# Last attention stage with two pairs of score banks, four exponential buffers, TensorE's order written out and the weights' casts on GpSimd; first stage's variance in two passes

## What was changed

In stage 1 ScalarE makes the squares once instead of twice; VectorE adds the two tiles, casts the sum to its high part and subtracts for the low part, so the variance takes 2 matmuls instead of 4, and it stands behind `fc(n)` in TensorE's order. In stage 5 there are two pairs of score banks, four buffers of E and two of PT; the second pair of banks also serves the last pair's transposes, and o_ps and ot_ps alternate as output banks. VectorE does all four shifts ahead of the scalings. TensorE's and ScalarE's orders are written out, with 6 + 2 + 4 filler matmuls ahead of the tail in place of the 8 + 2 at the start and the 5 + 3 for each pair. All 12 casts of the weights go from ScalarE to GpSimd.

```diff
@@ stage 1
-        sq_parts, squares_parts = parts("sq", [P, 2, W]), parts("squares", [P, W])
+        sq_parts, squares_parts = parts("sq", [P, W]), parts("squares", [P, W])
...
                     pe.wait_ge((sq_low, sq_high)[part], n + 1)
-                    for m in range(2):
-                        mm = pe.matmul(var_ps[:], ones_r[:], sq_parts[part][:, m], start=(part == 1 and m == 0), stop=(part == 0 and m == 1))
+                    mm = pe.matmul(var_ps[:], ones_r[:], sq_parts[part][:], start=(part == 1), stop=(part == 0))
...
-                variance(n)
                 if n == 0:
                     pe.wait_ge(fc_split, 3)
                 fc(n)
+                variance(n)
...
-                act.activation(sq_parts[1][:], c[:], ACT.Square).then_inc(sq_high, 1)
...
-                split_low(dve, sq_parts[0][:], sq[:], sq_parts[1][:]).then_inc(sq_low, 1)
+                dve.tensor_tensor(sq[:, 0], sq[:, 0], sq[:, 1], ALU.add).then_inc(sq_summed, 1)
+                dve.wait_ge(sq_summed, n + 1)
+                dve.tensor_copy(sq_parts[1][:], sq[:, 0]).then_inc(sq_high, 1)
+                dve.wait_ge(sq_high, n + 1)
+                split_low(dve, sq_parts[0][:], sq[:, 0], sq_parts[1][:]).then_inc(sq_low, 1)
@@ attention_stage
-        E = sb("E", [P, 2, H, S])
-        PT = sb("PT", [P, H // 2, P])
+        E = sb("E", [P, 2 if chunk_count > 1 else BC // 2, H, S])
+        PT = sb("PT", [P, min(2, 3 - BUFS), H // 2, P])
...
+            z = ps("z", (P, 2, W))
+            z0, z1 = z[:, 0], z[:, 1]
+        def score_bank(pr):
+            return s_ps if chunk_count > 1 or pr % 2 == 0 else z
+        def turned_bank(pr):
+            return t_ps if chunk_count > 1 or pr < BC // 2 - 1 else z
+        def out_bank(pr):
+            return o_ps if chunk_count > 1 or pr % 2 == 0 else ot_ps
...
                 for k in range(len(coming.split_names) * coming.PIECES):
+                    coming.split_high(pool.tensor_copy, pool, k)
                     coming.split_low(pool, k)
...
+                elif not LAST and pr > 1:
+                    pe.wait_ge(e_ready, pr - 1)
...
-                if chunk_count == 1:
-                    keep_warm(pe, g, z1[:], 5)
...
-                if chunk_count == 1:
-                    keep_warm(pe, g, z1[:], 3)
@@ TensorE, one chunk (before: keep_warm 8, scores 0, keep_warm 2, scores 1, body)
+                keys.project_v(pe, ot_ps, 1, 0)
+                keep_warm(pe, g, o_ps[:], 6)
+                scores(0, 0, 0)
+                scores(0, 1, 0)
+                keep_warm(pe, g, o_ps[:], 2)
+                scores(0, 2, 0)
+                transposes(0, 0)
+                scores(0, 3, 0)
+                weigh(0, 0, 0)
+                transposes(1, 0)
+                pe.wait_ge(v_copied[1], 4)
+                keep_warm(pe, g, ot_ps[:], 4)
+                transposes(2, 0)
+                weigh(1, 0, 0)
+                transposes(3, 0)
+                turn(0, 0)
+                weigh(2, 0, 0)
+                turn(1, 0)
+                weigh(3, 0, 0)
+                project_half(0)
+                turn(2, 0)
@@ ScalarE, one chunk (the casts of 12 pieces between its steps are gone)
+                keys.copy_v(act, ot_ps, 1, 0, 0)
+                copy_turned(0, 0)
+                exponentials(1, 0)
+                exponentials(2, 0)
+                copy_turned(1, 0)
+                exponentials(3, 0)
+                copy_turned(2, 0)
+                copy_turned(3, 0)
@@ VectorE, one chunk
-                shift(0, 0)
-                shift(1, 0)
+                for pr in range(PAIRS):
+                    shift(pr, 0)
+                for pr in range(PAIRS):
+                    scale(pr, 0)
```

More of the change, by code:

```diff
@@ L232, in conv_mlp_stage @@
         fc_ready, scaled_ready, s_ready, y_ready = sem("fc_ready"), sem("scaled_ready"), sem("s_ready"), sem("y_ready")
+        sq_summed = sem("sq_summed")
         squares_ready, y_var_ready, y_log_ready, rstd_ready, normed = (
@@ L797, in attention_stage @@
         ot_ps = ps("ot_ps")
-        z0 = ps("z0")
-        z1 = router.ps if router else ps("z1")
+        if chunk_count > 1:
+            z0, z1 = ps("z0"), router.ps if router else ps("z1")
+        else:
+            z = ps("z", (P, 2, W))
[6 more added lines that the diff above has]
+            return o_ps if chunk_count > 1 or pr % 2 == 0 else ot_ps
         c_loaded, k_copied, v_ready, v_copied, first_spread = keys.c_loaded, keys.k_copied, keys.v_ready, keys.v_copied, keys.first_spread
@@ L811, in attention_stage @@
         later_ot, HW = s_ps[:, 0], W // 2
+        first_ot = ot_ps if chunk_count > 1 else s_ps[:, 1]
         y_halves = (z0[:, 0:HW], ot_ps[:, 0:HW])
@@ L892, in scores @@
                     pe.wait_ge(first_spread, 2 * pr + 2)
-                if inside(n, -1) or pr:
+                if LAST and (inside(n, -1) or pr):
                     pe.wait_ge(e_ready, n * PAIRS + pr)
+                elif not LAST and pr > 1:
+                    pe.wait_ge(e_ready, pr - 1)
+                s_ps = score_bank(pr)
                 for b in range(2):
@@ L908, in transposes @@
             def transposes(pr, n):
-                if chunk_count == 1:
-                    keep_warm(pe, g, z1[:], 5)
                 pe.wait_ge(exp_ready, n * PAIRS + pr + 1)
-                if inside(n, -1) or pr:
+                if LAST and (inside(n, -1) or pr) or 0 < pr < PAIRS - 1:
                     pe.wait_ge(pt_copied, (n * PAIRS + pr) * 2)
+                t_ps = turned_bank(pr)
                 for half in range(2):
@@ L916, in transposes @@
                         mm = pe.transpose(t_ps[:, half, c * P:(c + 1) * P],
-                                          E[:, pr % 2, half * 8 + 2 * c:half * 8 + 2 * c + 2, :], ident[:])
+                                          E[:, pr % E.shape[1], half * 8 + 2 * c:half * 8 + 2 * c + 2, :], ident[:])
                     mm.then_inc(pt_ready, 1)
             def weigh(pr, n, u):
-                if chunk_count == 1:
-                    keep_warm(pe, g, z1[:], 3)
                 pe.wait_ge(pt_copied, (n * PAIRS + pr) * 2 + 2)
@@ L925, in weigh @@
                     pe.wait_ge(keys.v_whole_copied, 4 * n + 4)
-                if not LAST and pr == 2:
-                    pe.wait_ge(v_copied[1], 4)
-                if inside(n, -1) or pr:
+                if LAST and (inside(n, -1) or pr):
                     pe.wait_ge(o_scaled, n * PAIRS + pr)
+                elif not LAST and pr > 1:
+                    pe.wait_ge(o_scaled, pr - 1)
+                o_ps = out_bank(pr)
                 for hp in range(H // 2):
@@ L933, in weigh @@
                         a, c = divmod(left, 2)
-                        mm = pe.matmul(o_ps[b * S:(b + 1) * S, hp * 2 * DV:(hp + 1) * 2 * DV], PT[:, tile * 4 + b * 2 + c, a * S:(a + 1) * S],
+                        mm = pe.matmul(o_ps[b * S:(b + 1) * S, hp * 2 * DV:(hp + 1) * 2 * DV], PT[:, pr % PT.shape[1], tile * 4 + b * 2 + c, a * S:(a + 1) * S],
                                        Vbd[:, u, 2 * pr + b, hp], start=True, stop=True)
@@ L941, in turn @@
                     pe.wait_ge(ot_copied, n)
-                bank, at = (later_ot, pr - PAIRS // 2) if n == LAST and pr >= PAIRS // 2 else (ot_ps, pr)
+                bank, at = (later_ot, pr - PAIRS // 2) if n == LAST and pr >= PAIRS // 2 else (first_ot, pr)
                 pe.transpose(bank[:, at * P:(at + 1) * P], O[:, pr % 2], ident[:]).then_inc(ot_ready, 1)
@@ L962, in beside @@
                         keys.project_k(pe, z1[:], n + 2, u)
-                if pr == 0 and not LAST:
-                    keys.project_v(pe, z0, 1, u)
                 if pr == 1 and inside(n, 1):
@@ L1014, in _ @@
                 keys.project_out(pe, g["centre"], z0[:])
+                scores(0, 0, 0)
+                keep_warm(pe, g, o_ps[:], 8)
+                scores(0, 1, 0)
+                chunks(body)
+                project_half(0)
             else:
@@ L1050, in copy_half, with copy_turned @@
                 act.wait_ge(ot_ready, LAST * PAIRS + (half + 1) * PAIRS // 2)
-                act.activation(OT[:, half * HW:(half + 1) * HW], (ot_ps[:], later_ot)[half][:, 0:HW], ACT.Identity, bias=bias[:, 2:3]).then_inc(ot_copied, 1)
+                act.activation(OT[:, half * HW:(half + 1) * HW], (first_ot[:, 0:HW], later_ot[:, 0:HW])[half], ACT.Identity, bias=bias[:, 2:3]).then_inc(ot_copied, 1)
             def exponentials(pr, n):
                 act.wait_ge(e_ready, n * PAIRS + pr + 1)
-                act.activation(E[:, pr % 2], E[:, pr % 2], ACT.Exp, scale=DH ** -0.5).then_inc(exp_ready, 1)
+                e = pr % E.shape[1]
+                act.activation(E[:, e], E[:, e], ACT.Exp, scale=DH ** -0.5).then_inc(exp_ready, 1)
+            def copy_turned(pr, n):
+                pair = n * PAIRS + pr
+                t_ps = turned_bank(pr)
+                for half in range(2):
+                    act.wait_ge(pt_ready, pair * 2 + half + 1)
```

(27 more changed lines are left out.)

## The program it belongs to

```python
# first stage: h = conv(x) * silu(gate(x)); normalized over its 256 channels
v = jnp.var(h, axis=-1, keepdims=True)
hn = (h - mean) * rsqrt(v + EPS) * ln_g + ln_b
# second layer's cross attention, post-norm
q, k, v = split_heads(x @ Wq + bq), split_heads(ctx @ Wk + bk), split_heads(ctx @ Wv + bv)
p = softmax(where(mask == 0, -1e9, q @ k.T / sqrt(8)))
x = layernorm(x + (p @ v) @ Wo + bo)
```

## The kernel as it stood

| | before |
|---|---|
| times of 3 runs, us | 596.95, 596.5, 598.88 |
| profiled execution, us | 597.65, its span 595.6 (slowest core; others 586.3 to 593.7) |
| busy: TensorE, VectorE, ScalarE, GpSimd | 548.5 (92%), 379.3 (64%), 327.8 (55%), 221.0 (37%) us |
| stage 1, steady part (28 to 128 us of the span), TensorE busy | 99.87 of 100.00 us |
| stage 5, first matmul to first instruction of stage 6 | 497.99 to 536.65 us |
| stage 5, ScalarE's casts of the weights | 504.66 to 528.28 us |

### Profiler output for the unedited kernel

How to read it: one execution, slowest core, us unless ns; L and a number is a source line. 1 busy time by engine, 2 the same in 40 slices (tenths; PEclk the granted TensorE clock), 3 DMA queues, 4 the chain that set the end, 5 groups by cost and what they waited for, 6 DMA issues and landing times. The chain is left out here.

```text
span 595.6 us, 11573 instructions; the slowest of 8 cores (586.3 to 595.6 us)
## 1 busy us (share of the span) xinstructions
PE 548.5 (92%) x4671; PEld 389.8 (65%) x4671; DVE 379.3 (64%) x705; ACT 327.8 (55%) x538; POOL 221.0 (37%) x218
## 2 busy tenths in 40 slices
PE   4899999997999999998999888898999997988996
PEld 2677777755777777776666553555578874655774
DVE  1545555569778887874487847999766522515554
ACT  3167777687777877775456338000034516656665
POOL 1435766816414333300055253131542100653553
PEclk9899999999999999999999999999999999989999
DMA  8920000001232222200000005000000000200000
GB/s 213 297 83 0 2 1 1 0 1 36 65 63 48 46 42 41 37 2 1 2 0 2 0 23 193 1 0 1 1 2 3 2 3 4 89 2 1 0 2 18
DMA packets 9732, 19.77 MB, mean 33 GB/s; under 512 B 4112, under 2 KB 5904, under 8 KB 8784
## 3 DMA queue, kind: packets, MB, share of 16 engines
q1 hardware_dynamic: 9680, 19.04, 12.0%
HBM read 15.11 MB, written 0.26 MB: 26 GB/s over the span
## 5 line engine op out<-in xcount | busy, mean ns | idle before, releaser
L1130 DVE TENSOR_REDUCE s_top<-s_s_ps 128x16 f32<-128x1024 f32 x36 | 44.1, 1225 | 28.2 <-PE s_s_ps L900 19.7
L727 POOL CAST s_Qbd<-s_Q 32x512 fp32r<-32x512 f32 x56 | 34.0, 607 | 70.0 <-ACT s_Q L685 67.1
L1055 ACT ACTIVATE s_E<-s_E 128x1024 f32<-128x1024 f32 x36 | 38.1, 1058 | 26.5 <-DVE s_E L1132 26.3
L934 PEld LDWEIGHTS s_o_ps<-s_Vbd,s_PT 128*64 128x64 f32 x1152 | 36.5, 138 | 16.1 <-issue 8.8
L1132 DVE TENSOR_TENSOR s_E<-s_s_ps,s_top 128x1024 f32<-128x1024 f32 x36 | 44.1, 1225 | 1.2
L1374 POOL TENSOR_TENSOR s_h<-s_u,s_a 128x512 f32<-128x512 f32 x16 | 20.2, 1285 | 60.2 <-PE s_up_ps L1269 44.6
L900 PE MATMUL s_s_ps<-s_Kbd,s_Qbd 64*128 64x256 f32 x432 | 36.2, 299 | 6.8 <-DVE s_E L1132 4.5
L2442 ACT ACTIVATE s_share<-s_E 128x128 f32<-128x128 f32 (+7 forms) x8 | 5.5, 693 | 66.3 <-DVE s_E L2570 66.3
L1088 ACT COPY s_PT<-s_t_ps 128x512 f32<-128x512 f32 x72 | 38.2, 584 | 6.2 <-PE s_t_ps L916 6.0
L934 PE MATMUL s_o_ps<-s_Vbd,s_PT 128*64 128x18 f32 x1152 | 40.1, 212 | 1.6 <-ACT s_PT L1088 1.6
L916 PE MATMUL s_t_ps<-ident,s_E 128*128 128x128 f32 x288 | 39.1, 279 | 0.0
(11 more groups left out here) (485 smaller groups left out, 1439.0 us busy)
## 6 DMA issues: line engine op xcount, KB each, us to landing
s_Kbd<-s_K SPq DMA_DIRECT2D x112, 32.0 KB
s_C<-in_ctxT SPq DMA_DIRECT2D x9, 256.0 KB, 2.8
others<-in_xT SPq DMA_DIRECT2D x1, 1792.0 KB, 13.8
s_raw_experts<-in_s_gate SPq DMA_DIRECT2D x1, 1280.0 KB, 9.1
s_raw_experts<-in_s_up SPq DMA_DIRECT2D x1, 1280.0 KB, 11.7
s_raw_experts<-in_s_down SPq DMA_DIRECT2D x1, 1280.0 KB, 5.6
s_w_down<-in_s_down SPq DMA_DIRECT2D x1, 1024.0 KB, 11.9
s_raw_experts<-in_s_gate SPq DMA_DIRECT2D x1, 1024.0 KB, 14.0
```

Source lines behind the costliest of these rows:

```text
L727: pool.tensor_copy(Qbd[rows, part, :, i % 2], Q[rows, part].bitcast(F32)).then_inc(placed, 1)
L934: mm = pe.matmul(o_ps[b * S:(b + 1) * S, hp * 2 * DV:(hp + 1) * 2 * DV], PT[:, tile * 4 + b * 2 + c, a * S:(a + 1) * S], Vbd[:, u, 2 * pr ...
L1055: act.activation(E[:, pr % 2], E[:, pr % 2], ACT.Exp, scale=DH ** -0.5).then_inc(exp_ready, 1)
L1130: dve.tensor_reduce(top[:, e], s, AX_X, ALU.max).then_inc(top_ready, 1)
```

## Measured

The kernel now needs 1.6% less time.

The changed kernel takes 588.19 us (median of 4 runs) against 596.9 us before (median of 4). The ratio is 0.9841, with a 95% interval of 0.9812 to 0.9871: faster by 1.6%, or by 9.5 us of 596.9 (the two medians are 8.7 us apart). One run of 646.93 us, in which the four cores of one die were clocked lower throughout, counts in the median of 588.19 us but is left out of the ratio; in the experiments stage 6 is likewise read on die 0 (cores 0 to 3) where die 1 was clocked lower.

A forecast was written before the change was run, and what follows sets the result against it. The prediction took a chain of waits between TensorE and VectorE to bound stage 5, and a full TensorE stage 1. 596.95 less 9 and 3 gave 585 us, set at 585.5; range 581.5 to 591 us, eight times in ten.

The forecast's parts named there:

- the shorter chain of the last attention stage (stage 5): Stage 5, first maximum to last reciprocal: 24.97 us before; the last reciprocal would come near 518.5 us, 9 us earlier.
- 0.5 us that had been added for caution: Whole kernel: forecast raised from 585 to 585.5 us, since hand-overs seldom shrink fully.
- 9.8 us had been forecast: Stage 5, VectorE's four shifts: with two sets of score banks they run without a pause, 9.8 us.
- some 6 us had been forecast: Stage 5, behind the last subtraction: exponential, transposes, copies and weighing, with waits and ScalarE's backlog, some 6 us in all.
- Stage 5's 9 us: Stage 5 as a whole: gains about 9 us.
- left the tail unchanged: Stage 5, behind the last reciprocal: the tail keeps its length.
- had GpSimd end about when the attention does: End of stage 5: GpSimd ends near 526 us, about when the attention's tail does (527.6 us).
- 28 us had been forecast: Stage 5, GpSimd: twelve pieces of low part and cast take 27.1 us, about 28 with hand-overs.
- its route to the other side: Stages 5, 6 and 1: TensorE at half clock, GpSimd's casts slowed, stage 1 gaining nothing; about 600 us; slower by over 0.5%: 0.02.
- Stage 1's 3 us: Stage 1 as a whole: 3.6 us over 8 chunks, less about 0.6 us, counted as 3 us.
- The 0.45 us for two matmuls: Stage 1, where TensorE is full: two matmuls fewer save 0.45 us a chunk.
- 0.6 us as the cost of the variance's later place in the last two chunks: Stage 1, last two chunks: the later variance holds the logarithm back and takes about 0.6 us of the gain.

## Review

### Why the prediction was right, and which of its terms were off

The prediction said 585.5 us (581.5 to 591 us) and faster; measured were 588.19 us and 1.6%. Its largest term, the shorter chain of the last attention stage (stage 5), held step by step. Three sizes were off: 1.1 us too much gain in that stage, 1.3 us too much in stage 1, and 1.1 us that stage 6 lost and the sum left out; against them stood 0.5 us that had been added for caution.

The steps of stage 5 on core 0, whose clock stayed up in all of these kernels, in us (the third column of numbers leaves the casts on ScalarE):

| step | before | casts alone moved | banks, buffers and orders alone | changed kernel | changed kernel, 3 casts given back to ScalarE |
|---|---|---|---|---|---|
| first matmul to first maximum | 4.66 | 4.66 | 4.66 | 4.66 | 4.65 |
| first maximum to the end of the last subtraction | 16.59 | 15.83 | 9.66 | 9.66 | 9.65 |
| from there to the last reciprocal | 7.79 | 7.27 | 8.29 | 5.44 | 5.44 |
| from there to the attention's last instruction | 6.53 | 5.60 | 6.64 | 6.58 | 6.04 |
| from there to the first instruction of stage 6 | 0.82 | 0.94 | 0.83 | 2.24 | 0.83 |

**The main cause, as predicted: the shifts no longer wait for scores.** With one pair of score banks and the old order, TensorE's scores and VectorE's shifts (maximum and subtraction) took turns, and the four shifts took 16.59 us. With two pairs of banks and the new order they stand end to end and take 9.66 us; 9.8 us had been forecast. That is 6.9 us of the 7.8 us that the stage became shorter on this core, and the kernel with the casts left on ScalarE has all of it, while the one with the casts alone moved has 0.8 us of it. The banks, the buffers of E and PT and the orders with their fillers were changed together in every run, so their shares are not shown. The rows of the kernel before, core 0, have both: the scores of the second and third pair wait for a subtraction to free the bank, those of the fourth don't, and stand behind fillers and transposes in TensorE's order:

```profile
504.22 0.62 PE L900 MATMUL s_s_ps<-s_Kbd,s_Qbd 64*128 64x256 f32 x6 [2.13 <-DVE s_E L1132]
...
508.12 0.62 PE L900 MATMUL s_s_ps<-s_Kbd,s_Qbd 64*128 64x256 f32 x6 [0.61 <-DVE s_E L1132]
...
512.37 1.25 PE L66 MATMUL s_z<-ones 128*128 128x512 bf16 x5
513.46 1.04 PE L916 MATMUL s_t_ps<-ident,s_E 128*128 128x128 f32 x8
514.43 0.62 PE L900 MATMUL s_s_ps<-s_Kbd,s_Qbd 64*128 64x256 f32 x6
```

The casts' move shortened the step behind the shifts, from 8.29 to 5.44 us (some 6 us had been forecast), but it gave 1.4 us of that back at the end of the stage. So it is worth 1.5 us on top of the banks, and more where ScalarE's last weights land late or TensorE's clock falls in the stage: with the casts left on ScalarE the stage took up to 33.3 us.

**Stage 5's 9 us: the chain gave more, GpSimd took it back.** From the first maximum to the last reciprocal 9.1 us had been forecast; 9.3 us came on core 0 and 9.9 us on the slowest core (24.97 less 15.09 us). The step that failed is what comes behind: the prediction left the tail unchanged and had GpSimd end about when the attention does. GpSimd's twelve pieces took 27.7 us, 28 us had been forecast, but the attention ended at 26.3 us, so GpSimd now holds the barrier, and 2.24 us pass behind the attention's last instruction instead of 0.82 us. With three of its casts given back to ScalarE the stage took 26.6 us, 2.0 us less.

The comparison had gone by the slowest core, whose attention ended 37.8 us behind the stage's start before the change, where the others' ended at 35.6 to 35.8 us; less 9 us that is 28.8 us, just behind GpSimd's 28 us, where on the others it is 26.6 to 26.8 us, clearly ahead of it. Most of that core's extra time lay in its tail, 8.2 us from the last reciprocal to the attention's end against 6.5 us on the others, and TensorE's granted clock fell there, as the table by stretches of the kernel before shows (columns: stretch, its length, busy PE, PEld, DVE, ACT, POOL, granted clock, DMA share, GB/s):

```profile
525.00:529.00 4.00, 2.87 (x44) 2.17 (x43) 0.55 (x2) 3.32 (x6) 1.90 (x2) 1.00 0.00 0
529.00:533.00 4.00, 4.00 (x13) 1.95 (x13) 0.97 (x2) 1.24 (x3) 2.65 (x2) 0.58 0.00 0
```

That the attention's own tail kept its length (6.53 and 6.58 us) was luck: without ScalarE's last casts it took 5.60 us when the casts alone were moved, and in the changed kernel the two halves of the attention's last product, both inputs in SBUF, took 1.75 instead of 0.76 us together beside GpSimd's work, while the shifts, with one input in PSUM, stayed at 1.22 us. The Trainium skill, "SBUF — State Buffer", section "Who interferes with whom", says that VectorE's instructions with two SBUF inputs contend with GpSimd's reads; these rows agree.

**Stage 6: not in the sum.** It takes 60.1 instead of 59.0 us, though the change leaves it alone. TensorE idles 3.4 us ahead of the barrier because GpSimd is late, and the first gate matmuls behind it run at the lower of its two clock levels: 0.43 us apart instead of 0.23 us. With 11 more filler matmuls in that gap, and likewise with three casts given back to ScalarE (1.2 us of idle time), they were 0.23 us apart on all eight cores, and stage 6 took 58.9 to 59.05 us again on the four cores compared. The prediction named a lower clock in stage 6 only in its route to the other side, and laid it to the fewer fillers in stage 5; in stage 5 the granted clock of the changed kernel stayed at 1.00 until TensorE's wait at the barrier. The Trainium skill, "TensorE: Matmul & The Clock Gate", section "What's actually happening", has 1.2 GHz as the state of an idle array and activity as what releases it; the kernel with the fillers agrees.

**Stage 1's 3 us: 1.7 us came.** The 0.45 us for two matmuls was nearly whole in a steady chunk (13.64 to 13.22 us, 0.42 us). But the interval into the chunk before the last grew by 0.65 us, and the last one shrank by only 0.2 us; another 0.2 us came from the last `mlp` matmul to the stage's end (2.9 to 2.7 us). The prediction had 0.6 us as the cost of the variance's later place in the last two chunks; with the variance put back ahead of fc these intervals were 0.83 and 0.24 us shorter, so the place costs 1.1 us there. With stage 1's change alone the stage shrank by the same 1.7 us, and nothing behind it grew. What the prediction had not seen is what the later place is good for: with the variance ahead of fc, TensorE waited in the steady chunks for VectorE's three steps (the sum of the two tiles, the cast and the subtraction), most of them took 14.62 us, and from its first `mlp` matmul to its last the stage took 1.9 us more than before the change instead of 1.7 us less. Those steps run at up to 2.3 times their own length beside GpSimd's work: the sum takes 1.40 us and the subtraction 1.56 us in a steady chunk of the changed kernel, and 0.69 us each in the last chunk, with GpSimd's work over. VectorE's rows of that steady chunk, and below them the sum of the last chunk, core 1:

```profile
80.21 1.40 DVE L525 TENSOR_TENSOR s_sq<-s_sq 128x512 f32<-128x512 f32 x1 [0.32 <-ACT s_sq L467]
81.64 0.72 DVE L527 CAST s_sq_high<-s_sq 128x512 fp32r<-128x512 f32 x1
82.39 1.56 DVE L246 TENSOR_TENSOR s_sq_low<-s_sq,s_sq_high 128x512 fp32r<-128x512 f32 x1
...
118.50 0.69 DVE L525 TENSOR_TENSOR s_sq<-s_sq 128x512 f32<-128x512 f32 x1 [1.17 <-ACT s_sq L467]
```

### What to carry to other kernels

Take a stage's length from all cores before subtracting from it: the slowest core may be slow for a reason that the change doesn't touch, and it can hide which engine will end last. When a change shortens the chain of a stage and loads a helper engine, compare the ends of both at the barrier: the later one sets the stage, and the idle time that it leaves TensorE can be paid again at the start of the next one through the clock, as it was here. A step with both inputs in SBUF that is moved to VectorE costs its length beside GpSimd, not its length alone, and where its consumer stands in TensorE's order decides whether that is seen.

### What the runs showed of the hardware

- Filler matmuls can pay at a barrier: 11 of them in a gap of 3.4 us took 1.1 us off the next stage and added nothing to their own.
- The granted clock can fall in the middle of a stage whose TensorE never stands idle for long: with 2.74 and 2.80 us busy in two stretches of 4 us, and no idle stretch above 1.3 us, it went to 0.55 and 0.50. On three more cores it fell later in the stage, and on the four others that ran the same program not at all; the stage took 31.5 to 33.3 us where it fell, and 30.1 to 30.8 us where it didn't.
- VectorE's sum and subtraction of 512 columns with both inputs in SBUF take 0.69 us alone and 1.40 to 1.58 us beside GpSimd's work; its shifts, with an input in PSUM, kept their 1.22 us.
